# A first stage re-ordered: loads in order of use, normalisations on ScalarE, two norms in one scale, the weight split later

## The chip, the cores and the metric

The kernel runs on one core of one Trainium2 chip. The metric is the device time of one execution in microseconds (us). Five engines matter: TensorE (PE in the profile, PEld its weight loads), VectorE (DVE), ScalarE (ACT), GpSimd (POOL), and SyncE (SP), which issues most of the loads.

## The reference

Two layers, each a cross-attention and a feed-forward part, are applied to x, 16 batches of 128 tokens by 256 features in float32. The change lies at the very start, in the first cross-attention and in the two norms that lead to the self-attention after it:

```python
def _layernorm(x, axis=-1, eps=1e-05):
    m = jnp.mean(x, axis=axis, keepdims=True)
    v = jnp.var(x, axis=axis, keepdims=True)
    return (x - m) / jnp.sqrt(v + eps)
...
x = x + _L0_xattn_ref(_layernorm(x), ctx_2048, mask_BxS2_bk0)   # softmax(x @ ctx.T / 16, masked) @ ctx
x = x + _L0_ffn_ref(_layernorm(x), L0_ffn_ln1_w, ...)
...
def rmsnorm(x, w):                                              # first thing in _L0_ffn_ref
    v = jnp.mean(jnp.square(x), axis=-1, keepdims=True)
    return x * jax.lax.rsqrt(v + 1e-6) * w
h = rmsnorm(y, ln1_w)                                           # y = _layernorm(x); then h @ wq, h @ wk, h @ wv
```

So after the first cross-attention each token's row is layer-normalised to y, which is the residual of what follows, and y is normalised once more by its root mean square to h, which goes into the projections. The mean square of y is v / (v + eps) with the variance v of the row, so both scales can be had from the one variance.

## The kernel before, in words

The program is a row of stages; a stage is one `nc.Block`, with an instruction list per engine, and ends in a barrier of all engines. The first stage is `phase_a` (lines 71 to 350), the second `phase_attention` (from line 352; its split matmuls are recorded under the helper lines 793 to 795). All order inside a stage is written by hand: each engine runs its list in order, and `wait_ge` on semaphores ties the lists together.

`phase_a` treats the 16 tiles (batches) in four groups of four, and VectorE's statistics in two halves of eight tiles.

- **Loads.** SP issues four X loads, one per group (line 118), then the context by rows, `ctxn` (119), then two pairs' attention weights in one load (120). ACT's queue issues the mask (185), the small vector ln1 (186) and the transposed context `ctxT`, 2 MB (187).
- **POOL** builds the identity and the causal mask, turns the mask into a bias (138) once the mask and ln1 are there, waits for the weights (140), and splits them: two copies to the reduced format (142), two subtractions for the low part (145).
- **VectorE** computes for a half: `bn_stats` per tile (280), `bn_aggr` (283), variance plus epsilon (285), and the reciprocal square root by `rsqrt_steps` (54 to 63), ten small dependent instructions, each waiting on the one before through `link`. Then it normalises the eight tiles itself, x minus mean times root (328). This is done for both halves, then the valid flags are reduced from the mask (332), then come the row maxima of the first two groups' scores (290). `finish(g)` (293) scales the readout and adds it to X (302). After `finish(1)` comes `normalise(0)` (307): the statistics of the new X, Y by eight tensor_scalar operations (312), and a second root for the root mean square (314 to 318). `finish(2)`, `finish(3)` and `normalise(1)` follow, and last the low part of the transposed h, `hT_lo` (347).
- **ACT** copies transposed tiles from PSUM (`act_lnT`, 153), does the exponentials (161), copies the transposed probabilities (168), then scales Y to h (`act_h`, 180) and writes the high part of the transposed h (199).
- **PE** turns the normalised tiles (208), computes the scores and adds the mask bias (221, 224), turns the probabilities (232), reads out the context (242), in a pipeline of one step per group, and last turns h (260).

The order of ACT's list in the kernel before:

```python
for i in range(GROUPS + 2):
    for step, g in ((act_lnT, i), (act_exp, i - 1), (act_pT, i - 2)):
        if 0 <= g < GROUPS:
            step(act, g)
act.wait_ge(small_in, 32)
act_h(act, 0)
```

and of PE's: `(pe_turn_x, i), (pe_scores, i - 1), (pe_turn_p, i - 2), (pe_av, i - 3)`.

Of the kernel before, what the change touches and what calls it, by code (L numbers as in the profile page):

```python
# [9 lines left out]
ALU = mybir.AluOpType  # L10
# [4 lines left out]
P = 128  # L15
# [55 lines left out]
def phase_a(nc, e, ins, w, mw, fw):  # L71
# [5 lines left out]
    with ExitStack() as ctx:  # L77
# [3 lines left out]
        def sem(name):  # L81
# [11 lines left out]
        va, rs, rr, nt, nu, nmax, sums, rec = (  # L93
            sb(n, [P, BATCHES]) for n in ("va", "rs", "rr", "nt", "nu", "nmax", "sums", "rec"))
# [9 lines left out]
        ctx_in, ctxT_in, small_in, w_in = sem("ctx_in"), sem("ctxT_in"), sem("small_in"), sem("w_in")  # L104
        zeroed, ident_done, consts, bias_done, w_hi = (sem(n) for n in ("zeroed", "ident", "consts", "bias", "w_hi"))
        chain, valid_done, ln_ready, ln_out, x_turned, lnT_out = (
            sem(n) for n in ("chain", "valid_done", "ln_ready", "ln_out", "x_turned", "lnT_out"))
        scores_done, max_done, exp_done, pT_done, pT_out, av_done, x_added = (
            sem(n) for n in ("scores", "max", "exp", "pT_done", "pT_out", "av", "x_added"))
        y_ready, rms_ready, h_in, h_turned, h_hi, h_lo = (  # L110
            sem(n) for n in ("y_ready", "rms_ready", "h_in", "h_turned", "h_hi", "h_lo"))

        with nc.Block() as block:  # L113
            @block.sync
            def _(sp):
                for g in range(GROUPS):
                    tiles = slice(g * GROUP, (g + 1) * GROUP)
                    sp.dma_start(e.X[:, tiles], ins["x"][tiles].rearrange("b p d -> p b d")).then_inc(x_in[g], 16)
                sp.dma_start(ctxn[:], ins["ctx"].rearrange("b p d -> p b d")).then_inc(ctx_in, 16)
                sp.dma_start(w.raw[:], ins["w_attn"][:, 0:2]).then_inc(w_in, 16)  # L120

            @block.gpsimd
            def _(pool):
# [46 lines left out]
            def act_h(act, g):  # L170

                act.wait_ge(y_ready, g // 2 + 1)
                act.wait_ge(rms_ready, g // 2 + 1)
# [10 lines left out]
            def _(act):  # L184
                act.dma_start(mask8[:], ins["mask"].rearrange("b m -> (b m)").partition_broadcast(P)).then_inc(small_in, 16)
                act.dma_start(w.ln1[:], ins["ln1"]).then_inc(small_in, 16)
                act.dma_start(ctxT, ins["ctxT"].rearrange("(k p) t -> p k t", p=P)).then_inc(ctxT_in, 16)
# [23 lines left out]
            def pe_scores(pe, g):  # L211
                pe.wait_ge(lnT_out, KT * g + KT)
                if g == 0:
                    pe.wait_ge(ctxT_in, 16)
                    pe.wait_ge(bias_done, 1)
# [49 lines left out]
            def _(ve):  # L265
# [7 lines left out]
                def statistics(half, last):  # L273

                    tiles = range(half * HALF_TILES, (half + 1) * HALF_TILES)
                    cols = slice(half * HALF_TILES, (half + 1) * HALF_TILES)
                    for t in tiles:
                        if last is not None and t % GROUP == 0:
# [5 lines left out]
                    link(done)  # L284
                    link(ve.tensor_scalar(va[:, cols], mv[:, cols, 1], LN_EPS, None, ALU.add))
                    rsqrt_steps(ve, link, va[:, cols], rs[:, cols], nt[:, cols], nu[:, cols], last)
# [19 lines left out]
                def normalise(half):  # L306

                    cols = slice(half * HALF_TILES, (half + 1) * HALF_TILES)
                    ve.wait_ge(x_added, 2 * half + 2)
                    statistics(half, None)  # L310
                    for t in range(half * HALF_TILES, (half + 1) * HALF_TILES):
# [1960 lines left out]
```

## Time and profile before

| | |
|---|---|
| time, median of 3 runs | 1747.74 us (1747.59 to 1748.08) |
| profiled execution, first to last instruction (span) | 1742.8 us |
| the profiled execution's own time | not listed; the median is 4.94 us above its span |
| PE busy | 1557.5 us, 89% of the span |
| VectorE busy | 924.6 us, 53% |
| POOL busy | 687.6 us, 39% |
| ACT busy | 611.2 us, 35% |
| first stage | from 0 to about 103.2 us |

The span runs from the first to the last instruction of one execution. Busy times are averages over stages with different limits, so a change in one stage has to be read from the instructions of that stage: the timeline shows them in order of time, neighbours of one kind on one engine merged into one row with their count, and in brackets the idle time ahead of them with what ended it. A merged row gives its start and the time from there to the end of its last instruction.

### The profile page before, as it was taken

What the parts mean: (1) busy time and instruction counts of PE and PEld (TensorE: products, weight loads), DVE (VectorE), ACT (ScalarE), POOL (GpSimd) and SP (SyncE); (2) the same over time, 40 slices, a digit from 0 to 9 for tenths busy, and PEclk for the clock granted to TensorE, in tenths of its full rate; (3) what the DMA queues carried; (4) which work ended last, traced back from release to release, by engine and by line L of the source; (5) the groups of instructions that cost most, each with busy time, mean ns of one, the idle gap of its engine ahead of it and who ended that gap; (6) DMA issues with size and microseconds to landing.
All of it is one profiled execution on the core that took longest, in us unless ns stands there. A gap on an engine that the chain in (4) does not pass through costs nothing. (4 is left out here: it accounts for less than half of the span.)

```text
span 1742.8 us, 25938 instructions
## 1 busy us (share of the span) xinstructions
PE 1557.5 (89%) x9584; PEld 1348.2 (77%) x9584; DVE 924.6 (53%) x1700; ACT 611.2 (35%) x1821; POOL 687.6 (39%) x535
## 2 busy tenths in 40 slices
PE   2579999999999868999999999968999999578887
PEld 2469999989999857777777777756899998467776
DVE  6543443333346755333333333455666666599995
ACT  0334444444444432222222222233555555211111
POOL 4114430421335521272726354241444443165654
PEclk9779999999999968999999999979999999788888
DMA  5020110010000010010100100040000000000000
GB/s 199 1 102 1 73 49 1 1 50 1 1 1 1 1 54 1 1 54 1 53 0 22 31 0 0 0 172 2 2 1 2 0 1 1 0 4 10 9 12 15
DMA packets 13899, 40.43 MB, mean 23 GB/s; under 512 B 1648, under 2 KB 8112, under 8 KB 12144
## 3 DMA queue, kind: packets, MB, share of 16 engines
q1 hardware_dynamic: 12960, 36.43, 6.1%
q10 hardware_dynamic: 848, 2.76, 0.4%
q8 instruction: 60, 0.98, 0.2%
q14 instruction: 31, 0.25, 0.0%
HBM read 37.09 MB, written 2.10 MB: 22 GB/s over the span
## 5 line engine op out<-in xcount | busy, mean ns | idle before, releaser
L1034 POOL TENSOR_TENSOR in_lo<-inner,in_hi 128x512 fp32r<-128x512 f32 x100 | 128.4, 1284 | 295.8 <-ACT in_hi L993 295.8
L1017 DVE TENSOR_TENSOR gated<-m_bank,silu 128x512 f32<-128x512 f32 x100 | 69.1, 691 | 280.1 <-PE m_bank L795 279.1
L601 POOL TENSOR_TENSOR b_prob<-b_prob,b_rec 128x512 f32<-128x512 f32 x64 | 66.7, 1042 | 304.8 <-DVE b_rec L570 304.8
L988 ACT ACTIVATE silu<-m_bank 128x512 f32<-128x512 f32 x100 | 59.7, 598 | 354.5 <-PE m_bank L795 354.5
L793 PE MATMUL m_bank<-m_hT_hi,m_hi 128*128 128x512 f32 x400 | 158.3, 396 | 0.1
L794 PE MATMUL m_bank<-m_hT_lo,m_hi 128*128 128x512 f32 x400 | 157.6, 394 | 0.0
L795 PE MATMUL m_bank<-m_hT_hi,m_lo 128*128 128x512 f32 x400 | 157.2, 393 | 0.0
L515 ACT ACTIVATE b_prob<-b_prob,b_nmax 128x128 f32<-128x128 f32 x256 | 99.3, 389 | 85.6 <-DVE b_nmax L564 85.6
L793 PE MATMUL m_bank<-m_hi,in_hi 128*128 128x256 f32 x400 | 122.1, 305 | 0.2 <-POOL in_lo L1034 0.2
L1567 ACT ACTIVATE t_prob<-t_bank,t_nmax 128x128 f32<-128x128 f32 x256 | 90.3, 368 | 90.6 <-DVE t_nmax L1641 90.6
L795 PE MATMUL m_bank<-m_hi,in_lo 128*128 128x256 f32 x400 | 111.7, 279 | 0.0
L794 PE MATMUL m_bank<-m_lo,in_hi 128*128 128x256 f32 x400 | 111.5, 279 | 0.0
L793 PE MATMUL b_ring<-hT_hi,w_hi 128*128 128x512 f32 x256 | 106.5, 416 | 2.8 <-PEq L113 2.5
L1674 POOL TENSOR_TENSOR t_q<-t_q,t_rot 64x512 f32<-64x512 f32 x64 | 89.1, 1391 | 44.7 <-DVE t_q L1601 38.4
L795 PE MATMUL b_ring<-hT_hi,w_lo 128*128 128x512 f32 x256 | 101.1, 395 | 0.0
L794 PE MATMUL b_ring<-hT_lo,w_hi 128*128 128x512 f32 x256 | 100.5, 393 | 0.0
L560 DVE TENSOR_TENSOR b_prob<-b_sc,causal 128x512 f32<-128x512 f32 x64 | 44.2, 691 | 105.3 <-PE b_sc L442 105.0
L533 DVE COPY v<-b_ring 128x512 f32<-128x512 f32 x64 | 44.3, 692 | 94.4 <-PE b_ring L795 94.4
L793 PEld LDWEIGHTS m_bank<-m_hi,in_hi 128*128 128x128 f32 x400 | 74.9, 187 | 24.7 <-issue 24.2
L795 PEld LDWEIGHTS m_bank<-m_hT_hi,m_lo 128*128 128x128 f32 x400 | 76.0, 190 | 16.6
L1681 POOL TENSOR_TENSOR t_prob<-t_prob,t_rec 128x512 f32<-128x512 f32 x32 | 33.3, 1041 | 138.6 <-DVE t_rec L1612 138.6
L793 PEld LDWEIGHTS m_bank<-m_hT_hi,m_hi 128*128 128x128 f32 x400 | 76.3, 191 | 13.2 <-ACT silu L988 0.5
(307 smaller groups left out, 4593.7 us busy)
## 6 DMA issues: line engine op xcount, KB each, us to landing
m_raw<-in_w_moe SPq DMA_DIRECT2D x20, 448.0 KB, 3.5
w_raw<-in_w_attn SPq DMA_DIRECT2D x6, 1024.0 KB, 5.2
fw_raw<-in_w_ffn SPq DMA_DIRECT2D x1, 3072.0 KB, 10.5
fw_raw<-in_w_moe SPq DMA_DIRECT2D x5, 448.0 KB, 9.3
X<-in_x SPq DMA_DIRECT2D x4, 512.0 KB, 13.4
fw_raw<-in_ctxT ACTq DMA_DIRECT2D x1, 2048.0 KB, 12.3
a_ctxn<-in_ctx SPq DMA_DIRECT2D x1, 2048.0 KB, 19.2
w_raw<-in_w_attn SPq DMA_DIRECT2D x1, 2048.0 KB, 17.2
```

Of the source, the lines that this page charges most:

```text
L515: act.activation(prob[:, h, b], prob[:, h, b], ACT.Exp, bias=nmax[:, j % 2, h, b:b + 1], accum_out=sums[:, j % 2, h, b:b + 1]).then_inc(ex ...
L533: ve.tensor_copy(v[:, j % 2, t:t + 2].rearrange("p t c -> p (t c)"), ring[u % RING][:]).then_inc(v_out, 1)
L560: ve.tensor_tensor(prob[:, h], sc_ps[h][:].rearrange("p (b m) -> p b m", b=GROUP), w.causal[:].unsqueeze(1).broadcast_to([P, GROUP, P]), A ...
L601: pool.tensor_tensor(prob[:, h], prob[:, h], over_groups(rec[:, j % 2, h]), ALU.mult).then_inc(norm_done, 1)
L793: pe.matmul(out, l_hi, r_hi, start=start, stop=False, skip_group_check=True)
L794: pe.matmul(out, l_hi, r_lo, start=False, stop=False, skip_group_check=True)
L795: return pe.matmul(out, l_lo, r_hi, start=False, stop=stop, skip_group_check=True)
L988: act.activation(silu[:, i % 2], g_ps[i % 2][:], ACT.Silu).then_inc(silu_done, 1)
L1017: ve.tensor_tensor(gated[:, par], u_ps[par][:], silu[:, par], ALU.mult).then_inc(gated_done, 1)
L1034: pool.tensor_tensor(in_lo[:, i % RING], inner[:, i % 2], in_hi[:, i % RING].bitcast(F32), ALU.subtract).then_inc(in_lod, 1)
L1567: act.activation(prob[:, i % 2, h, b], sc_ps[h][:, b * P:(b + 1) * P], ACT.Exp, bias=nmax[:, i % 2, h, b:b + 1], accum_out=sums[:, i % 2, ...
L1674: pool.tensor_tensor(q[rows, i % 2, h], q[rows, i % 2, h], rot[rows, :], ALU.add).then_inc(q_sum, 1)
```

## The change

Five things are done in `phase_a`.

1. **Loads.** `ctxT` moves from ACT's queue to SP's and is cut in two; SP's order becomes X of groups 0 and 1, the first half of ctxT, X of groups 2 and 3, the second half, then ctxn, then the weights in two loads.
2. **Input normalisation.** VectorE only computes root and shift (minus mean times root); ACT normalises the tiles, `Identity` with scale and bias, in its own list, a group ahead of `act_lnT`. The valid reduce moves between the two halves of VectorE's statistics.
3. **One scale.** After the cross-attention, both roots come from one run of `rsqrt_steps` on 16 columns: 1/sqrt(v + eps) for Y and 1/sqrt((1 + e2) v + eps e2) for h, and ACT makes h from X rather than from Y.
4. **Y on POOL.** The eight Y operations per half move from VectorE to POOL.
5. **Weight split.** The high part is copied by ACT after the softmax's last copy, the low part is subtracted by POOL between the two halves of Y.

```diff
@@ loads @@
-                for g in range(GROUPS):
-                    tiles = slice(g * GROUP, (g + 1) * GROUP)
-                    sp.dma_start(e.X[:, tiles], ins["x"][tiles].rearrange("b p d -> p b d")).then_inc(x_in[g], 16)
+                for half in range(2):
+                    for g in (2 * half, 2 * half + 1):
+                        tiles = slice(g * GROUP, (g + 1) * GROUP)
+                        sp.dma_start(e.X[:, tiles], ins["x"][tiles].rearrange("b p d -> p b d")).then_inc(x_in[g], 16)
+                    cols = slice(half * HALF_TILES * P, (half + 1) * HALF_TILES * P)
+                    sp.dma_start(ctxT[:, :, cols], ins["ctxT"][:, cols].rearrange("(k p) t -> p k t", p=P)).then_inc(ctxT_in[half], 16)
                 sp.dma_start(ctxn[:], ins["ctx"].rearrange("b p d -> p b d")).then_inc(ctx_in, 16)
-                sp.dma_start(w.raw[:], ins["w_attn"][:, 0:2]).then_inc(w_in, 16)
+                for n in range(2):
+                    sp.dma_start(w.raw[:, n], ins["w_attn"][:, n]).then_inc(w_in[n], 16)
@@ POOL @@
+            def pool_y(pool, half):
+                pool.wait_ge(scales_ready, half + 1)
+                for t in range(half * HALF_TILES, (half + 1) * HALF_TILES):
+                    pool.tensor_scalar(e.Y[:, t], e.X[:, t], mv[:, t, 0:1], rs2[:, 0, t:t + 1], ALU.subtract, ALU.mult)
-                pool.wait_ge(w_in, 16)
-                for n in range(2):
-                    pool.tensor_scalar(w.hi[:, n], w.raw[:, n], 1.0, None, ALU.mult).then_inc(w_hi, 1)
+                pool_y(pool, 0)
                 for n in range(2):
                     pool.wait_ge(w_hi, n + 1)
                     pool.tensor_tensor(w.lo[:, n], w.raw[:, n], w.hi[:, n].bitcast(F32), ALU.subtract)
+                pool_y(pool, 1)
@@ ACT @@
+            def act_normal(act, g):
+                act.wait_ge(ln_ready, g // 2 + 1)
+                if g >= 2:
+                    act.wait_ge(x_turned, g - 1)
+                for b in range(GROUP):
+                    t = g * GROUP + b
+                    last = act.activation(xn[:, g % 2, b], e.X[:, t], ACT.Identity, scale=rs[:, t:t + 1], bias=shift[:, t:t + 1])
+                last.then_inc(ln_out, 1)
+            def act_weights(act, n):
+                act.wait_ge(w_in[n], 16)
+                act.activation(w.hi[:, n].rearrange("p a k c -> p (a k c)"), w.raw[:, n].rearrange("p a k c -> p (a k c)"),
+                               ACT.Copy).then_inc(w_hi, 1)
...
-                    last = act.activation(xn[:, g % 2, b], e.Y[:, t], ACT.Copy, scale=rr[:, t:t + 1])
+                    last = act.activation(xn[:, g % 2, b], e.X[:, t], ACT.Identity, scale=rs2[:, 1, t:t + 1],
+                                          bias=shift2[:, t:t + 1])
...
+                act_normal(act, 0)
                 for i in range(GROUPS + 2):
+                    if i + 1 < GROUPS:
+                        act_normal(act, i + 1)
...
+                act_weights(act, 0)
                 act_h(act, 0)
+                act_weights(act, 1)
@@ VectorE @@
+                def normalise_input(half):
+                    cols = slice(half * HALF_TILES, (half + 1) * HALF_TILES)
+                    statistics(half, True)
                     link(ve.tensor_scalar(va[:, cols], mv[:, cols, 1], LN_EPS, None, ALU.add))
+                    rsqrt_steps(ve, link, va[:, cols], rs[:, cols], nt[:, cols], nu[:, cols])
+                    ve.scalar_tensor_tensor(out=shift[:, cols], in0=mv[:, cols, 0], scalar=-1.0, in1=rs[:, cols], op0=ALU.mult,
+                                            op1=ALU.mult).then_inc(ln_ready, 1)
@@ normalise(half) @@
-                    for t in range(half * HALF_TILES, (half + 1) * HALF_TILES):
-                        done = ve.tensor_scalar(e.Y[:, t], e.X[:, t], mv[:, t, 0:1], rs[:, t:t + 1], ALU.subtract, ALU.mult)
-                    done.then_inc(y_ready, 1)
-                    link(ve.tensor_tensor(nt[:, cols], rs[:, cols], rs[:, cols], ALU.mult))
-                    link(ve.tensor_tensor(nt[:, cols], nt[:, cols], mv[:, cols, 1], ALU.mult))
-                    link(ve.tensor_scalar(va[:, cols], nt[:, cols], RMS_EPS, None, ALU.add))
-                    rsqrt_steps(ve, link, va[:, cols], rr[:, cols], ...)
+                    ve.tensor_scalar(va2[:, 0, cols], mv[:, cols, 1], LN_EPS, None, ALU.add)
+                    link(ve.tensor_scalar(va2[:, 1, cols], mv[:, cols, 1], 1.0 + RMS_EPS, LN_EPS * RMS_EPS, ALU.mult, ALU.add))
+                    rsqrt_steps(ve, link, va2[:, :, cols], rs2[:, :, cols], nt2[:, :, cols], nu2[:, :, cols])
+                    ve.scalar_tensor_tensor(out=shift2[:, cols], in0=mv[:, cols, 0], scalar=-1.0, in1=rs2[:, 1, cols],
+                                            op0=ALU.mult, op1=ALU.mult).then_inc(scales_ready, 1)
-                for half in range(2):
-                    statistics(half, lambda instruction: instruction.then_inc(ln_ready, 1))
-                    ve.wait_ge(ln_ready, half + 1)
-                    for g in (2 * half, 2 * half + 1):
...
-                            done = ve.tensor_scalar(xn[:, g % 2, b], e.X[:, t], mv[:, t, 0:1], rs[:, t:t + 1], ...)
+                normalise_input(0)
                 ve.wait_ge(small_in, 32)
-                ve.tensor_reduce(valid[:], mask8[:]..., X_AXIS, ALU.max).then_inc(valid_done, 1)
+                link(ve.tensor_reduce(valid[:], mask8[:]..., X_AXIS, ALU.max))
+                normalise_input(1)
                 maxima(0)
```

PE waits for each half of ctxT ahead of that half's first scores; the rest of its list is as before.

## Rows read from the trace of the kernel before

**Rows 1.** windows: stretch, us, PE, PEld, DVE, ACT, POOL busy (count), clock, DMA share, GB/s

```profile
0.00:103.20 103.20, 37.47 (x180) 32.39 (x180) 67.73 (x203) 24.90 (x69) 23.51 (x15) 0.77 0.24 84
103.20:624.00 520.80, 508.82 (x3584) 469.92 (x3584) 226.04 (x412) 237.32 (x768) 176.17 (x116) 0.99 0.06 24
```

**Rows 2.** timeline of VectorE, first half of the first stage (start us, us, engine, line)

```profile
14.24 1.40 DVE L280 BATCH_NORM_STATS2 a_st<-X 128x6 f32<-128x256 f32 x4 [5.15 <-DMA X<-in_x]
...
18.58 2.67 DVE L328 TENSOR_SCALAR a_xn<-X,a_mv,a_rs 128x256 f32<-128x256 f32 x8
...
26.80 16.93 DVE L328 TENSOR_SCALAR a_xn<-X,a_mv,a_rs 128x256 f32<-128x256 f32 x8
...
45.95 1.29 DVE L290 TENSOR_REDUCE a_nmax<-a_bank 128x4 f32<-128x512 f32 x2
```

**Rows 3.** timeline of POOL, the weight split

```profile
28.18 10.90 POOL L142 TENSOR_SCALAR w_hi<-w_raw 128x2048 fp32r<-128x2048 f32 x2 [18.36 <-DMA w_raw<-in_w_attn]
...
39.05 9.02 POOL L145 TENSOR_TENSOR w_lo<-w_raw,w_hi 128x2048 fp32r<-128x2048 f32 x2
```

**Rows 4.** timeline of VectorE and POOL around 625 us

```profile
625.55 8.70 DVE L63 SCALAR_TENSOR_TENSOR m_rs<-m_nu,m_rs 128x8 f32<-128x8 f32 x1
...
625.42 8.80 POOL L1086 TENSOR_TENSOR X<-X,Y 128x4096 f32<-128x4096 f32 x1
```

**Rows 5.** timeline of the first stage's second half and of the next stage's start

```profile
56.37 1.66 DVE L302 SCALAR_TENSOR_TENSOR X<-a_bank,a_rec,X 128x256 f32<-128x256 f32 x4 [7.77 <-PE a_bank L242]
...
70.60 2.67 DVE L312 TENSOR_SCALAR Y<-X,a_mv,a_rs 128x256 f32<-128x256 f32 x8
...
75.68 0.17 DVE L297 RECIPROCAL a_rec<-a_sums 128x4 f32<-128x4 f32 x1
...
89.07 2.67 DVE L312 TENSOR_SCALAR Y<-X,a_mv,a_rs 128x256 f32<-128x256 f32 x8
...
94.15 1.40 DVE L347 SCALAR_TENSOR_TENSOR hT_lo<-a_bank,ln,hT_hi 128x512 fp32r<-128x512 f32 x2
...
94.32 1.71 ACT L180 ACTIVATE a_xn<-Y,a_rr 128x256 f32<-128x256 f32 x4 [9.67 <-issue]
...
103.28 0.77 PE L793 MATMUL b_ring<-hT_hi,w_hi 128*128 128x512 f32 x1 [2.49 <-PEq L113]
```

**Rows 6.** windows, the first 7.4 us (columns as in rows 1)

```profile
0.00:7.40 7.40, 0.00 (x0) 0.00 (x0) 0.00 (x0) 1.28 (x1) 1.71 (x10) 1.00 0.62 172
```

**Rows 7.** timeline of ACT, the table load and the Identity form of another stage

```profile
2.19 1.28 ACT L153 ACT_TABLE_LOAD   x1 [2.19 <-issue]
...
1156.47 2.07 ACT L772 ACTIVATE k_xn<-X,k_shift,k_rs 128x256 f32<-128x256 f32 x4
```

**Rows 8.** timeline of PE and ACT, attention on the context

```profile
20.10 1.94 PE L208 MATMUL a_bank<-ident,a_xn 128*128 128x128 f32 x8 [20.10 <-DVE a_xn L328]
...
25.05 3.62 PE L221 MATMUL a_bank<-fw_raw 128*128 128x128 f32 x16
...
28.32 0.75 PE L224 MATMUL a_bank<-m_hi,ident_r 128*128 128x512 f32 x1
...
28.89 1.05 PE L208 MATMUL a_bank<-ident,a_xn 128*128 128x128 f32 x8
...
29.78 1.95 PE L221 MATMUL a_bank<-fw_raw 128*128 128x128 f32 x16
...
48.06 1.09 ACT L153 ACTIVATE fw_raw<-a_bank 128x512 f32<-128x512 f32 x2
...
54.35 1.89 PE L242 MATMUL a_bank<-a_ctxn,a_probT 128*128 128x256 f32 x8
```

**Rows 9.** groups of POOL by shape: count, busy us, mean ns of one

```profile
L138 POOL TENSOR_SCALAR m_hi<-a_mask 128x2048 fp32r<-128x2048 uint8 x1 | 1.9, 1900 | 5.2 <-DMA ln<-in_ln 5.2
...
L1354 POOL TENSOR_SCALAR k_wdq_hi<-k_wdq 128x192 fp32r<-128x192 f32 x1 | 0.7, 689 | 11.3 <-DMA k_wdq<-in_wdq 11.3
```

**Rows 10.** window at the start of the attention stage (columns as in rows 1)

```profile
103.20:107.20 4.00, 3.92 (x9) 3.14 (x10) 0.00 (x0) 0.60 (x1) 0.00 (x0) 0.50 0.75 262
```

More of the change, by code:

```diff
@@ L92, in phase_a @@
         st, mv = sb("st", [P, BATCHES, 6]), sb("mv", [P, BATCHES, 2])
-        va, rs, rr, nt, nu, nmax, sums, rec = (
-            sb(n, [P, BATCHES]) for n in ("va", "rs", "rr", "nt", "nu", "nmax", "sums", "rec"))
+        va, rs, nt, nu, shift, nmax, sums, rec = (
+            sb(n, [P, BATCHES]) for n in ("va", "rs", "nt", "nu", "shift", "nmax", "sums", "rec"))
+        va2, rs2, nt2, nu2 = (sb(n, [P, 2, BATCHES]) for n in ("va2", "rs2", "nt2", "nu2"))
+        shift2 = sb("shift2", [P, BATCHES])
         xn = sb("xn", [P, 2, GROUP, D])
@@ L103, in phase_a @@
         x_in = [sem(f"x_in{g}") for g in range(GROUPS)]
[L104 removed]
+        ctxT_in = [sem(f"ctxT_in{i}") for i in range(2)]
+        ctx_in, small_in, w_in = sem("ctx_in"), sem("small_in"), [sem(f"w_in{n}") for n in range(2)]
         zeroed, ident_done, consts, bias_done, w_hi = (sem(n) for n in ("zeroed", "ident", "consts", "bias", "w_hi"))
[L106 to L107 removed]
+        chain, ln_ready, ln_out, x_turned, lnT_out = (
+            sem(n) for n in ("chain", "ln_ready", "ln_out", "x_turned", "lnT_out"))
         scores_done, max_done, exp_done, pT_done, pT_out, av_done, x_added = (
             sem(n) for n in ("scores", "max", "exp", "pT_done", "pT_out", "av", "x_added"))
[L110 to L111 removed]
+        scales_ready, h_in, h_turned, h_hi, h_lo = (
+            sem(n) for n in ("scales_ready", "h_in", "h_turned", "h_hi", "h_lo"))
         with nc.Block() as block:
@@ L271, in link, with statistics @@
                     ve.wait_ge(chain, links[0])
-                def statistics(half, last):
+                def statistics(half, arriving):
                     tiles = range(half * HALF_TILES, (half + 1) * HALF_TILES)
-                    cols = slice(half * HALF_TILES, (half + 1) * HALF_TILES)
                     for t in tiles:
-                        if last is not None and t % GROUP == 0:
+                        if arriving and t % GROUP == 0:
                             ve.wait_ge(x_in[t // GROUP], 16)
@@ L316, in normalise @@
-                    link(ve.tensor_scalar(va[:, cols], nt[:, cols], RMS_EPS, None, ALU.add))
-                    rsqrt_steps(ve, link, va[:, cols], rr[:, cols], nt[:, cols], nu[:, cols],
-                                lambda instruction: instruction.then_inc(rms_ready, 1))
-                for half in range(2):
-                    statistics(half, lambda instruction: instruction.then_inc(ln_ready, 1))
-                    ve.wait_ge(ln_ready, half + 1)
-                    for g in (2 * half, 2 * half + 1):
-                        if g >= 2:
-                            ve.wait_ge(x_turned, g - 1)
-                        for b in range(GROUP):
-                            t = g * GROUP + b
-                            done = ve.tensor_scalar(xn[:, g % 2, b], e.X[:, t], mv[:, t, 0:1], rs[:, t:t + 1],
-                                                    ALU.subtract, ALU.mult)
-                        done.then_inc(ln_out, 1)
+                    statistics(half, False)
@@ L331, in _ @@
+                normalise_input(0)
                 ve.wait_ge(small_in, 32)
-                ve.tensor_reduce(valid[:], mask8[:].rearrange("p (b m) -> p b m", b=BATCHES), X_AXIS, ALU.max).then_inc(valid_done, 1)
-                ve.wait_ge(valid_done, 1)
+                link(ve.tensor_reduce(valid[:], mask8[:].rearrange("p (b m) -> p b m", b=BATCHES), X_AXIS, ALU.max))
+                normalise_input(1)
                 maxima(0)
```

9 lines of the change are left out of this document (3 added, 6 removed).

## The prediction

> **What bounds the kernel now.** I began with the windows by stage. Each stage ends in a barrier of all engines. The first ends with the PE start at 103.28 us; what it takes is paid in full. The attention stage after it is TensorE's: PE is busy 508.8 of 520.8 us, so nothing in it can give back or swallow what the first stage wins. In the first stage PE is busy 37.5 of 103.2 us and VectorE 67.7 [rows 1]. So the question is a chain of waits, not a sum of busy time.
>
> The timeline of VectorE shows the chain's first half. It waits for the second input load until 14.24. The eight normalisations of the first half take 2.67 us, the same eight of the second half 16.93 us [rows 2], and this second stretch lies beside POOL's weight split, two operations of 5.45 us and two of 4.5 [rows 3]. So VectorE's SBUF-to-SBUF operation is held while POOL works, and gets one turn between two POOL instructions. That is not only so for long operations: an eight-element scalar_tensor_tensor of the same reciprocal square root took 8.70 us beside one POOL instruction of 8.80 [rows 4]. In the second half the chain runs through VectorE: normalising Y and computing the second root take 75.68 - 70.60 = 5.08 us in the first half and 94.15 - 89.07 = 5.08 in the second, both on the path [rows 5].
>
> **The front, up to finish(0), now at 56.37** [rows 5]. *Loads.* SP's queue now carries two X loads (1.05 MB) first; the 0.26 MB mask on ACT's queue runs beside them, and the 2 MB of context that competed there are moved behind them on SP's. In the first 7.40 us the engines moved 172 GB/s, 1.27 MB [rows 6], so 1.31 MB are in at about 7.6. Bounds: 6.5 (fewer issues before it) and 14.24 (nothing gained). X loads 2 and 3, both context halves, ctxn and the weights wait on the same queue, but the total of bytes is unchanged and each is used later than it lands: the weights landed at 28.2 before [rows 3] and are wanted near 47.
>
> *VectorE.* From the load to the ready root 18.58 - 14.24 = 4.34 [rows 2], plus one link of 0.2 for the shift (13 links fill the 5.08 less eight Y operations of 2.67): 12.15. POOL's mask bias lies there and may hold one link for some tenths. *ACT* normalises a group with Identity in 2.07 [rows 7]: 14.25. The same rows hold a table load of 1.28. Whether Identity and Exp share a table no row shows; bounds are 0 and five reloads, 6.4. I take 0, as the Identity row came without a load.
>
> *PE and the rest* [rows 8]. Turn 1.94 (16.25); lnT 1.09 behind the second normalisation (17.5); turn of group 1 (19.45); scores at the slow pace 3.62 + 0.75 less overlap, 4.0 (23.5). Meanwhile VectorE does the valid reduce, 45.95 - 43.73 = 2.2 [rows 2], and the second half's root, 26.80 - 21.25 + 0.2 = 5.75, done at 20.15: ACT's group 2 goes 20.2 to 22.3, lnT, queued behind its wait, to 23.4, the maxima (0.65) are done at 24.15, exponentials (48.06 - 46.60 = 1.45) at 25.7, group 3 at 27.8, lnT at 28.9. PE, by then at the fast pace, turns groups 2 and 3 in 1.05 and scores in 1.95 + 0.4: turn at 29.0, scores 30.05 to 32.4, turn of probabilities to 33.0, readout 1.89 to 34.9. So finish(0) starts at 35.0 instead of 56.37: **-21.4**. If PE stayed slow it would be 2.5 later; if it were fast from the start 3 earlier. The old 16 us wait behind POOL is gone because the split comes later, and VectorE no longer does these operations at all.
>
> **The middle.** From finish(0) to the first root 70.60 - 56.37 = 14.23 [rows 5], plus 0.4 (second variance, shift): scales ready at 49.6. Finish(2) then follows at once: **-5.1** of Y and second root, +0.4. POOL's subtractions are queued behind its new wait for these scales. ACT's two weight copies (eight times an Identity of 0.52, 4.2 each at the very most) lie before and between its waits for the first scales and for PE's turns; even so late the first is there before POOL subtracts, from 56.6: nothing on the path.
>
> Finish(2) to the second scales, unheld: 89.07 - 75.68 = 13.39 [rows 5] plus 0.4, at 63.4, again **-5.1** behind it. But POOL now works there: eight Y operations from 49.7, then two subtractions of 9.02 in all [rows 3]. A 256-element POOL tensor_scalar is not in the trace. Bounds: 1.90 x 256/2048 = 0.24 by the uint8 form, and about 1.5 if each of its two operations costs the 0.69 of the float form with 192 elements [rows 9]. I take 0.69 + 64 x 2.66 ns = 0.86, from the nearest row in type and size and the 5.45 per 2048 of rows 3. POOL is then busy until 49.7 + 6.9 + 9.0 = 65.6. VectorE reaches the two variance operations at 63.4 - 2.6 = 60.8, in the two subtractions, and is held as in rows 2 and 4 until 65.6. Thirteen links later, at 68.2, the scales are ready: **+4.8**. POOL's last eight Y operations then end at 75.1, beside the tail.
>
> **The tail.** From ACT's start 94.32 to the attention stage's first matmul 103.28 is 8.96 [rows 5]; two Identity groups cost 2.07 - 1.71 = 0.36 more each: **+0.7**. The hT_lo operations read PSUM and one SBUF tile; I cost their neighbourhood to POOL at nothing, as the mechanism above is shown for SBUF operands only. Start of attention 68.25 + 8.96 + 0.7 = 77.9 instead of 103.28.
>
> **Sum:** -21.4 - 5.1 - 5.1 + 0.8 + 4.8 + 0.7 = -25.3 us. Against the profiled execution's span that is 1742.8 - 25.3 = 1717.5; the median of the runs is 4.9 above that span, so 1747.74 - 25.3 = **1722.4**.
>
> **Rivals.**
> 1. *VectorE isn't held in the second root*, because its eight-element links slip between POOL's instructions. For it: each gap let one through in rows 2. Against: the 8.70 of rows 4, and thirteen links for one gap. Then -30.1: 1717.6.
> 2. *POOL's Y operations run at the rate of the uint8 form*, some 0.35 each: POOL is free at 61.5, the hold costs 0.7 instead of 4.8: 1718.3. For it the uint8 row, against it both float forms, 5.45 for 2048 elements and 0.69 for 192 [rows 3, 9]. The Trainium skill, page "GPSIMD Engine Reference", section "Engine selection", says that one-input operations on GpSimd run at about line rate; by that rule the sum would be this rival's. The float tensor_scalar of this trace, 5.45 us for 2048 elements, disagrees with it.
> 3. *POOL becomes the end of the stage*: at 1.5 each the subtractions end at 70.7, the scales come at 73.3 and the last Y at 85.3, after the tail: 1730.0.
> 4. *The order of the loads brings nothing*, X1 landing at 14.24 as before: +6.6, 1729.0.
> 5. *Slower*: at the attention stage's start the granted clock is 0.50 for 4.0 us [rows 10] and then 0.99 on the mean. The slow pace is 1.94 against 1.05 for eight turns, so a microsecond there loses 0.46. If the denser first stage left the clock low for long, 63 us at 0.50 would eat all 25.3 and 3.5 more; at 70 us the time is 1752. Nothing in the profile speaks for such a stretch: the clock rose within 4 us of dense work.
>
> **Chances.** Forecast 0.55, rival 1 0.14, rival 2 0.14, rival 3 0.08, rival 4 0.04, slower 0.03, no change 0.02 (several small terms wrong at once). A measurement of this kernel can tell about 0.2%, 3.5 us, from no change. All but the last two cases are faster by more: faster 0.95, same 0.02, slower 0.03. Range: from rival 1 with PE fast from the start, 1714, to rival 3 and a little, 1731.
>
> **What would show it.** In the new profile: X1's statistics start near 7.6; eight ACT operations of 2.07 per four stand where VectorE's 16.93 stood; finish(0) starts near 35; POOL's Y operations take 0.86 each; one variance operation of the second root shows about 4 us beside w_lo; the attention stage starts near 78. The prediction is wrong if those small operations show 0.17 each while POOL subtracts, if Exp and Identity swap tables, or if POOL ends last.

## The result, and the profile after

The changed kernel takes 1723.91 us, the median of four runs (1722.38 to 1726.72); the kernel before took 1747.91 us (four runs, 1747.59 to 1748.41, the three of the table of before among them). The ratio is 0.9853 with a 95% interval from 0.9832 to 0.9874: 24 us less. Forecast were 1722.4 us and a range from 1714 to 1731, so the sign, the size and the range held. The working behind them held less evenly, and the experiments found three versions faster than both kernels: all three take POOL's weight split away from the second root.

The first view is the windows of the first stage, of the attention stage, and of two short stretches inside the attention stage. Columns are as in [rows 1].

```profile
0.00:81.10 81.10, 35.57 (x180) 30.35 (x180) 47.03 (x151) 37.80 (x87) 31.79 (x29) 0.80 0.30 107
81.10:602.00 520.90, 511.52 (x3584) 472.58 (x3584) 224.23 (x400) 237.43 (x768) 176.06 (x116) 0.99 0.06 24
...
340.00:344.80 4.80, 2.85 (x25) 2.66 (x25) 0.10 (x1) 1.19 (x2) 2.04 (x2) 1.00 0.32 87
344.80:348.20 3.40, 3.40 (x12) 2.83 (x12) 2.82 (x5) 0.91 (x5) 0.00 (x0) 0.51 0.47 195
```

The stage ends at 81.1 us instead of 103.2 [rows 1]. VectorE's busy time in it fell from 67.7 to 47.0 us, ACT's rose from 24.9 to 37.8, POOL's from 23.5 to 31.8: the work was moved, not saved. VectorE's figures count as busy the time in which an operation is held, some 14.3 us before and 7.4 after. The second window here and in [rows 1] was cut at a round time, so 520.9 and 520.8 us are not the attention stage's length. It ends where VectorE, behind the barrier, starts on the next stage. These are that row of the kernel before and that of the changed one:

```profile
622.66 0.64 DVE L728 BATCH_NORM_AGGREGATE m_mv<-stats 128x2 f32<-128x6 f32 x8 [0.33 <-PEq L632]
...
602.91 0.64 DVE L754 BATCH_NORM_AGGREGATE m_mv<-stats 128x2 f32<-128x6 f32 x8 [0.33 <-PEq L658]
```

So the attention stage took 519.38 us before (from 103.28) and 521.78 us in the changed kernel (from 81.13): in this execution it swallowed 2.40 us of what the first stage won.

The next view is the timeline of the changed kernel's first stage, all engines, in order of time: start, duration, engine, line, operation, and in brackets the idle time ahead with what ended it.

```profile
8.05 2.93 DVE L311 BATCH_NORM_STATS2 a_st<-X 128x6 f32<-128x256 f32 x8 [8.05 <-DMA X<-in_x]
...
14.10 4.04 ACT L166 ACTIVATE a_xn<-X,a_shift,a_rs 128x256 f32<-128x256 f32 x8 [11.11 <-DVE a_shift L323]
...
21.25 3.27 PE L253 MATMUL a_bank<-fw_raw 128*128 128x128 f32 x16
...
22.13 2.07 ACT L166 ACTIVATE a_xn<-X,a_shift,a_rs 128x256 f32<-128x256 f32 x4 [2.75 <-DVE a_shift L323]
...
24.28 0.48 PE L256 MATMUL a_bank<-m_hi,ident_r 128*128 128x512 f32 x1
...
30.09 1.06 PE L239 MATMUL a_bank<-ident,a_xn 128*128 128x128 f32 x8 [1.25 <-ACT fw_raw L180]
...
35.47 1.66 DVE L340 SCALAR_TENSOR_TENSOR X<-a_bank,a_rec,X 128x256 f32<-128x256 f32 x4 [6.06 <-PE a_bank L274]
...
49.85 0.17 DVE L353 SCALAR_TENSOR_TENSOR a_shift<-a_mv,a_rs 128x8 f32<-128x8 f32 x1
...
50.12 9.65 POOL L133 TENSOR_SCALAR Y<-X,a_mv,a_rs 128x256 f32<-128x256 f32 x8 [39.94 <-DVE a_shift L353]
...
52.18 0.16 DVE L336 TENSOR_TENSOR a_rec<-a_rec,a_valid 128x4 f32<-128x4 f32 x1
...
59.73 8.95 POOL L156 TENSOR_TENSOR w_lo<-w_raw,w_hi 128x2048 fp32r<-128x2048 f32 x2
...
60.50 0.64 DVE L314 BATCH_NORM_AGGREGATE a_mv<-a_st 128x2 f32<-128x6 f32 x8
...
61.18 7.52 DVE L350 TENSOR_SCALAR a_va<-a_mv 128x8 f32<-128x8 f32 x1
...
71.10 2.08 ACT L206 ACTIVATE a_xn<-X,a_shift,a_rs 128x256 f32<-128x256 f32 x4 [12.14 <-DVE a_shift L353]
...
71.17 9.63 POOL L133 TENSOR_SCALAR Y<-X,a_mv,a_rs 128x256 f32<-128x256 f32 x8 [2.49 <-DVE a_shift L353]
...
79.06 1.41 DVE L373 SCALAR_TENSOR_TENSOR hT_lo<-a_bank,ln,hT_hi 128x512 fp32r<-128x512 f32 x2 [0.76 <-ACT hT_hi L230]
...
81.13 0.76 PE L819 MATMUL b_ring<-hT_hi,w_hi 128*128 128x512 f32 x1 [2.82 <-PEq L116]
```

Read downwards, this is the chain. The statistics of the first eight tiles run in one piece from 8.05 us, where the second load held half of them until 14.24 [rows 2]. ACT normalises the second half in 2.07 us a group, where VectorE's 16.93 us for two groups stood [rows 2]. finish(0) starts at 35.47 instead of 56.37 [rows 5]. Both scales of the first half are ready at 50.0, and those of the second at 71.1. In between stands the one bad row of the stage: **an eight-element tensor_scalar that took 7.52 us**, from 61.18 to 68.70, beside POOL's two subtractions, which end at 68.68. ACT waits 12.14 us for what comes out of it. At the end POOL's last Y is done at 80.80, a third of a microsecond behind VectorE's last row (80.47), and PE starts at 81.13.

The stage is 22.15 us shorter (103.28 - 81.13), while the profiled execution of the changed kernel has a span of 1724.9 us (its own time 1726.72, the longest of the four), 17.9 less than before's. The rest of the program took 1643.8 us here against 1639.5, with its code unchanged, and 2.4 of these 4.3 us lie in the attention stage. Of before's profiled execution only the span is on record. In every run with both, the time is 1.8 to 1.9 us above the span, so that execution was some 3 us faster than before's median, and its 1639.5 us are on the short side. The last row of the windows goes with the longer attention stage: for 3.4 us of the attention stage the granted clock is 0.51, the lower of TensorE's two levels (1.2 GHz), behind a stretch in which PE was busy 2.85 of 4.80 us at 1.00. The answering stretches of the kernel before, later by the 22.1 us, are both at 1.00, with PE busy 3.37 of 4.90 us in the first of them:

```profile
362.00:366.90 4.90, 3.37 (x30) 3.18 (x29) 0.20 (x1) 1.19 (x2) 2.30 (x2) 1.00 0.27 64
366.90:370.30 3.40, 3.39 (x18) 2.54 (x17) 3.11 (x6) 1.30 (x7) 0.00 (x0) 1.00 0.54 227
```

Of the ten profiled programs of this study only the changed kernel and vector_normalises (below) have such a dip near 345 us, and their attention stages are the two longest, 521.78 and 521.67 us, against 519.4 to 520.7 in the others. In all ten the rest took between 1637.6 and 1645.8 us, in no order with the first stage's length. So below a first stage is judged by PE's first matmul of the attention stage, and a whole kernel by its ratio and its times. The kernel before, measured again beside the experiments, took 1745.85 to 1754.45 us (nine runs on each of two chips, medians 1752.65 and 1749.32), so ratios with different bases are compared only where the times agree.

### The profile page after: what moved, and what is told of

The parts are those of the page before. It is cut to its first block and busy times, and to the rows that moved or that the text cites. A ratio compares the mean times of both kernels' runs of the same rounds, so it can differ in the third digit from the quotient of the medians.

```text
span 1724.9 us, 25921 instructions
## 1 busy us (share of the span) xinstructions
PE 1561.4 (91%) x9584; PEld 1352.9 (78%) x9584; DVE 901.8 (52%) x1648; ACT 624.7 (36%) x1839; POOL 696.0 (40%) x549
```

## The experiments

Each edit is on the changed kernel, unless another base is named. The start of the attention stage is 81.13 us in the changed kernel and 103.28 in the one before.

### The weight split ahead of the tail: weights_early

The two copies of the weights go between ACT's steps of the softmax, and POOL subtracts before it waits for any scale.

```diff
@@ ACT @@
+                        if step is act_exp and i in (3, 4):
+                            act_weights(act, i - 3)
...
-                act_weights(act, 0)
                 act_h(act, 0)
-                act_weights(act, 1)
@@ POOL @@
-                pool_y(pool, 0)
                 for n in range(2):
                     pool.wait_ge(w_hi, n + 1)
                     pool.tensor_tensor(w.lo[:, n], w.raw[:, n], w.hi[:, n].bitcast(F32), ALU.subtract)
+                pool_y(pool, 0)
                 pool_y(pool, 1)
```

> ACT copies the weights' high part in its waits for the third and the fourth maxima (from about 33 and 40 us), and POOL subtracts before the first scales instead of between the two halves of Y. Theory (VectorE's second variance operation was held 7.5 us by POOL's two subtractions): that operation takes 0.17 us, the second scales are ready near 63.7 instead of 71.0, POOL's last Y ends near 73.5, the attention stage starts near 73.8 instead of 81.1, the time falls by about 7 us to 1717. Rival A (the hold is no matter of the neighbour but of what the operation reads): 7.5 us again, no change. Rival B (POOL ends the stage by itself): the scales come early but the stage still ends by POOL's 9.65 us of Y behind them, start 73.8 as well, with ACT and VectorE done some tenths earlier.

The timeline of POOL, VectorE and PE of this kernel:

```profile
35.15 4.52 POOL L155 TENSOR_TENSOR w_lo<-w_raw,w_hi 128x2048 fp32r<-128x2048 f32 x1 [24.41 <-ACT w_hi L171]
...
42.09 4.51 POOL L155 TENSOR_TENSOR w_lo<-w_raw,w_hi 128x2048 fp32r<-128x2048 f32 x1 [2.42 <-ACT w_hi L171]
...
61.64 0.17 DVE L350 TENSOR_SCALAR a_va<-a_mv 128x8 f32<-128x8 f32 x1
...
64.27 9.63 POOL L133 TENSOR_SCALAR Y<-X,a_mv,a_rs 128x256 f32<-128x256 f32 x8 [4.03 <-DVE a_shift L353]
...
74.23 0.77 PE L819 MATMUL b_ring<-hT_hi,w_hi 128*128 128x512 f32 x1 [2.82 <-PEq L116]
```

The same tensor_scalar takes 0.17 us, the stage ends 6.90 us earlier, and the kernel takes 1716.41 us (1712.64 to 1716.84) against 1752.65 for the kernel before, measured beside it: ratio 0.979 [0.9774, 0.9806]. Its interval lies below that of the change as made, 0.9832 to 0.9874, and so do its times: the slowest of its five runs is 5.5 us below the fastest of the changed kernel. So the 7.5 us row was on the path, and the subtraction's place caused it. Rival B came true beside the theory: POOL's last Y ends at 73.90, and PE starts 0.33 behind it, as in the changed kernel.

### Only the second subtraction moved: second_sub_last

```diff
-                pool_y(pool, 0)
                 for n in range(2):
+                    pool_y(pool, n)
                     pool.wait_ge(w_hi, n + 1)
                     pool.tensor_tensor(w.lo[:, n], w.raw[:, n], w.hi[:, n].bitcast(F32), ALU.subtract)
-                pool_y(pool, 1)
```

> Only POOL's order is changed: Y of half 0, first subtraction, Y of half 1, second subtraction. Theory (the hold lasts as long as POOL's subtractions stand in a row): VectorE's variance operation starts at 61.2 and ends with the first subtraction at about 64.2, a hold of 3 instead of 7.5; the second scales come near 66.6; POOL then does Y until 76.3 and the second subtraction until 80.8, so the attention stage still starts near 81.1. Rival (the hold is set by something else, an instruction of ACT or a load): 7.5 us as before.

Timeline of POOL, VectorE and PE:

```profile
59.97 4.49 POOL L156 TENSOR_TENSOR w_lo<-w_raw,w_hi 128x2048 fp32r<-128x2048 f32 x1
...
61.20 3.30 DVE L349 TENSOR_SCALAR a_va<-a_mv 128x8 f32<-128x8 f32 x1
...
76.56 4.49 POOL L156 TENSOR_TENSOR w_lo<-w_raw,w_hi 128x2048 fp32r<-128x2048 f32 x1
...
81.39 0.77 PE L818 MATMUL b_ring<-hT_hi,w_hi 128*128 128x512 f32 x1 [7.29 <-PEq L116]
```

The hold shrinks from 7.52 to 3.30 us and ends with the one subtraction beside it (64.50 and 64.46). The start of the attention stage does not move: now POOL's second subtraction ends last, at 81.05. A single run gave 1720.85 us, 0.2% from the changed kernel, which the spread of the rest of the program covers. The stage had two ends close together: take away VectorE's and POOL's is left.

### The split back at its old place: split_old_place

Everything else of the change stays; POOL makes both parts of the weights when they land, as before.

```diff
@@ ACT @@
-                act_weights(act, 0)
                 act_h(act, 0)
-                act_weights(act, 1)
@@ POOL @@
-                pool_y(pool, 0)
+                for n in range(2):
+                    pool.wait_ge(w_in[n], 16)
+                    pool.tensor_scalar(w.hi[:, n], w.raw[:, n], 1.0, None, ALU.mult).then_inc(w_hi, 1)
                 for n in range(2):
                     pool.wait_ge(w_hi, n + 1)
                     pool.tensor_tensor(w.lo[:, n], w.raw[:, n], w.hi[:, n].bitcast(F32), ALU.subtract)
+                pool_y(pool, 0)
                 pool_y(pool, 1)
```

> One part undone: POOL copies and subtracts the weights as soon as they have landed, as in the kernel before, and ACT copies none. Theory (the old place cost time only because VectorE normalised the input there, and the readout's operations, with one operand in PSUM, are not held): finish(0) stays at 35.5, POOL is done with the split near 45 to 48, nothing holds the second root, the attention stage starts near 74, 7 us earlier than with the split moved. Rival (POOL beside the chain costs as much as before, whatever VectorE does there): the readout of finish(0) is held, finish(0) is 5 to 16 us later, the stage starts between 86 and 97.

Timeline of POOL, VectorE and PE:

```profile
26.01 10.70 POOL L155 TENSOR_SCALAR w_hi<-w_raw 128x2048 fp32r<-128x2048 f32 x2 [16.07 <-DMA w_raw<-in_w_attn]
...
29.02 0.64 DVE L337 TENSOR_TENSOR a_rec<-a_rec,a_valid 128x4 f32<-128x4 f32 x1
...
36.67 8.98 POOL L158 TENSOR_TENSOR w_lo<-w_raw,w_hi 128x2048 fp32r<-128x2048 f32 x2
...
37.75 0.17 DVE L336 RECIPROCAL a_rec<-a_sums 128x4 f32<-128x4 f32 x1
...
37.95 3.25 DVE L337 TENSOR_TENSOR a_rec<-a_rec,a_valid 128x4 f32<-128x4 f32 x1
...
42.02 1.66 DVE L341 SCALAR_TENSOR_TENSOR X<-a_bank,a_rec,X 128x256 f32<-128x256 f32 x4 [0.81 <-PE a_bank L275]
...
73.52 0.76 PE L820 MATMUL b_ring<-hT_hi,w_hi 128*128 128x512 f32 x1 [2.82 <-PEq L116]
```

Ratio 0.9798 [0.9779, 0.9818], median 1715.18 us (1712.89 to 1718.28; the changed kernel's runs begin at 1722.38). The start at 73.52 is the theory's 74, far from the rival's 86. **The old place of the split costs nothing that shows once VectorE no longer normalises the input**: finish(0) came at 35.58, against 35.47 in the changed kernel. Beside the subtractions one product of four elements a row is held, 3.25 us, but its reader, finish(1), waits for PE until 42.02 anyway. What the split holds in this stretch has slack. The second root, in the place that the change chose, had none.

### The kernel before with one wait: before_split_waits

The base is the kernel before. POOL waits with the split until VectorE has normalised all tiles; no work is moved between engines.

```diff
                 pool.wait_ge(w_in, 16)
+                pool.wait_ge(ln_out, GROUPS)
```

> The kernel before with one wait more: POOL starts its weight split only when the input's four groups are normalised. Nothing else is changed. Theory (16.93 us were a hold of 14.3): the second half's eight normalisations take 2.7 us, finish(0) comes at about 42 instead of 56.4, the attention stage starts near 89 instead of 103.3, the time falls by 14 to 1733.5: more than half of the whole change by one wait. Rival (the wait only moves the hold to the first root after the cross-attention, which then meets the subtractions): finish(0) at 42, but the first root is held by 4 to 9 us, start 93 to 98.

Timeline of VectorE, POOL and PE:

```profile
27.35 2.67 DVE L329 TENSOR_SCALAR a_xn<-X,a_mv,a_rs 128x256 f32<-128x256 f32 x8
...
30.18 10.70 POOL L143 TENSOR_SCALAR w_hi<-w_raw 128x2048 fp32r<-128x2048 f32 x2 [19.89 <-DVE a_xn L329]
...
42.08 1.66 DVE L303 SCALAR_TENSOR_TENSOR X<-a_bank,a_rec,X 128x256 f32<-128x256 f32 x4 [7.19 <-PE a_bank L243]
...
89.01 0.77 PE L794 MATMUL b_ring<-hT_hi,w_hi 128*128 128x512 f32 x1 [2.49 <-PEq L113]
```

The 16.93 us of [rows 2] become 2.67, finish(0) moves from 56.37 to 42.08, the stage ends at 89.01. So **14.27 of the change's 22.15 us are had by this one wait**, and the start lies outside the rival's 93 to 98. The whole kernel is at 0.9919 [0.9903, 0.9936].

### The loads as before: old_loads

X in four loads ahead of everything on SP's queue, both halves of ctxT on ACT's, all else as changed.

```diff
-                for half in range(2):
-                    for g in (2 * half, 2 * half + 1):
...
-                    sp.dma_start(ctxT[:, :, cols], ins["ctxT"][:, cols].rearrange("(k p) t -> p k t", p=P)).then_inc(ctxT_in[half], 16)
+                for g in range(GROUPS):
...
+                for half in range(2):
+                    cols = slice(half * HALF_TILES * P, (half + 1) * HALF_TILES * P)
+                    act.dma_start(ctxT[:, :, cols], ins["ctxT"][:, cols].rearrange("(k p) t -> p k t", p=P)).then_inc(ctxT_in[half], 16)
```

> The changed kernel with the loads issued as before: four X loads, ctxn and the weights on SP's queue, the transposed context on ACT's. Theory (the order brought the second X load from 14.2 to 8 us, but the first-half statistics then run in one piece behind it): the second load is in at 14.2, the first root is ready at 18.8 instead of 14.0, everything behind it moves by 4.8, the attention stage starts near 86 instead of 81.1. Rival (PE and the softmax set the pace behind, or the hold by POOL absorbs it): finish(0) within 2 us of 35.5.

Timeline of VectorE and PE:

```profile
13.72 1.41 DVE L311 BATCH_NORM_STATS2 a_st<-X 128x6 f32<-128x256 f32 x4 [4.03 <-DMA X<-in_x]
...
39.14 1.66 DVE L340 SCALAR_TENSOR_TENSOR X<-a_bank,a_rec,X 128x256 f32<-128x256 f32 x4 [5.58 <-PE a_bank L274]
...
65.03 8.46 DVE L350 TENSOR_SCALAR a_va<-a_mv 128x8 f32<-128x8 f32 x1
...
85.92 0.77 PE L819 MATMUL b_ring<-hT_hi,w_hi 128*128 128x512 f32 x1 [2.83 <-PEq L116]
```

In the changed kernel the order of the loads is worth 4.8 us of the stage (85.92 - 81.13): 3.7 are there by finish(0), and 0.9 come from the hold, which lasts 8.46 instead of 7.52. A single run gave 1729.71 us.

### Two roots again: two_roots

The base is split_old_place, where nothing is held in the second half. The second root runs by itself again, after the first, from the same variance.

```diff
-                    ve.tensor_scalar(va2[:, 0, cols], mv[:, cols, 1], LN_EPS, None, ALU.add)
+                    link(ve.tensor_scalar(va2[:, 0, cols], mv[:, cols, 1], LN_EPS, None, ALU.add))
+                    rsqrt_steps(ve, link, va2[:, 0, cols], rs2[:, 0, cols], nt2[:, 0, cols], nu2[:, 0, cols])
                     link(ve.tensor_scalar(va2[:, 1, cols], mv[:, cols, 1], 1.0 + RMS_EPS, LN_EPS * RMS_EPS, ALU.mult, ALU.add))
-                    rsqrt_steps(ve, link, va2[:, :, cols], rs2[:, :, cols], nt2[:, :, cols], nu2[:, :, cols])
+                    rsqrt_steps(ve, link, va2[:, 1, cols], rs2[:, 1, cols], nt2[:, 1, cols], nu2[:, 1, cols])
```

> On the version with the split at its old place, whose attention stage started at 73.5: the two reciprocal square roots after the cross-attention run one after the other again, ten links of 0.2 more per half. Theory (both halves' roots lie on the path): +2.1 per half, start near 77.7. Rival (the second half's alone counts, since ACT and PE have time between the halves): start near 75.6.

Timeline of VectorE and PE; the two L353 rows are the starts of the added roots:

```profile
48.42 0.17 DVE L351 TENSOR_SCALAR a_va<-a_mv 128x8 f32<-128x8 f32 x1
...
50.64 0.17 DVE L353 TENSOR_SCALAR a_va<-a_mv 128x8 f32<-128x8 f32 x1
...
66.34 0.17 DVE L353 TENSOR_SCALAR a_va<-a_mv 128x8 f32<-128x8 f32 x1
...
78.81 0.76 PE L821 MATMUL b_ring<-hT_hi,w_hi 128*128 128x512 f32 x1 [2.85 <-PEq L116]
```

The stage ends 5.29 us later than in its base (73.52), of which 0.82 came earlier, from finish(1) (42.84 against 42.02). The edit is not the cause of these: split_old_y_vector below, with its base's code up to there, has finish(1) at 42.90. So joining the roots is worth some 4.5 us, both halves together, and the rival's one half is refuted. From one variance to the next lie 2.22 us (50.64 - 48.42).

### VectorE normalises the input again: vector_normalises

```diff
-                act_normal(act, 0)
...
-                    if i + 1 < GROUPS:
-                        act_normal(act, i + 1)
...
-                    ve.scalar_tensor_tensor(out=shift[:, cols], in0=mv[:, cols, 0], scalar=-1.0, in1=rs[:, cols], op0=ALU.mult,
-                                            op1=ALU.mult).then_inc(ln_ready, 1)
+                    for g in (2 * half, 2 * half + 1):
+                        if g >= 2:
+                            ve.wait_ge(x_turned, g - 1)
+                        for b in range(GROUP):
+                            t = g * GROUP + b
+                            done = ve.tensor_scalar(xn[:, g % 2, b], e.X[:, t], mv[:, t, 0:1], rs[:, t:t + 1],
+                                                    ALU.subtract, ALU.mult)
+                        done.then_inc(ln_out, 1)
```

> The changed kernel with the input's normalisation back on VectorE, 0.33 a tile, nothing else undone: POOL's split is late, so it holds nothing there. Theory (ACT takes 0.52 a tile and queues lnT behind it, VectorE 0.33 but delays its own second half; the gain of the move lay in the hold, which the late split removes by itself): finish(0) at about 36.4 instead of 35.5, start near 82. Rival (16 tiles off VectorE's chain are worth their 5.3 us): finish(0) near 41, start near 86.5.

Timeline of VectorE and PE:

```profile
8.63 1.40 DVE L308 BATCH_NORM_STATS2 a_st<-X 128x6 f32<-128x256 f32 x4 [8.63 <-DMA X<-in_x]
...
25.07 2.67 DVE L325 TENSOR_SCALAR a_xn<-X,a_mv,a_rs 128x256 f32<-128x256 f32 x8
...
82.11 0.77 PE L822 MATMUL b_ring<-hT_hi,w_hi 128*128 128x512 f32 x1 [2.85 <-PEq L116]
```

Without the split beside it, VectorE's second half takes the 2.67 us of its first. The stage ends 0.98 us later, and the first load was 0.58 later itself (8.63 against 8.05). Moving the normalisation to ACT, the part with the most new code, is worth between 0.4 and 1 us as long as the split is late. With the split at its old place it should be worth far more, since there VectorE's own normalisation took 16.93 us [rows 2], while with ACT's finish(0) stayed at 35.58 (split_old_place). That is argued: no run has the changed kernel with just these two put back. A single run gave 1727.7 us.

### Y on VectorE, behind the scales: split_old_y_vector

The base is split_old_place; Y returns to VectorE, but behind finish(2) and behind the second low part of h (`own_y(half)` waits for the half's scales and does its eight operations), and ACT writes the high part of h for two groups before it makes the next h.

```diff
@@ POOL @@
-                pool_y(pool, 0)
-                pool_y(pool, 1)
@@ VectorE @@
                     finish(g)
+                    if g == 2:
+                        own_y(0)
...
                                                 op1=ALU.subtract).then_inc(h_lo, 1)
+                    if g == 1:
+                        own_y(1)
@@ ACT @@
-                    if g + 1 < GROUPS:
-                        act_h(act, g + 1)
+                    if g == 0:
+                        act_h(act, 1)
+                    if g == 2:
+                        act_h(act, 2)
+                        act_h(act, 3)
```

> The version with the split at its old place (start 73.5), with Y back on VectorE in two of its waits (after the third readout, and between the low parts of the transposed h), and ACT writing the second group's high part before the second scales instead of behind them. Theory (Y is free in those waits, the stage then ends with the chain of h alone, 1.2 us shorter): start near 72.2, time 1 us below that version's. Rival (Y's eight operations delay the third readout's follower or the low parts): start 74 to 75.

Timeline of VectorE and PE:

```profile
52.96 2.66 DVE L361 TENSOR_SCALAR Y<-X,a_mv,a_rs 128x256 f32<-128x256 f32 x8
...
66.15 2.67 DVE L361 TENSOR_SCALAR Y<-X,a_mv,a_rs 128x256 f32<-128x256 f32 x8
...
72.18 0.76 PE L830 MATMUL b_ring<-hT_hi,w_hi 128*128 128x512 f32 x1 [2.49 <-PEq L116]
```

Y fits into VectorE's gaps: the stage ends 1.34 us before that of split_old_place. Not all of that is Y's. In the base VectorE was done at 72.87 and POOL's last Y at 73.19, so Y off POOL can bring some 0.3; the other microsecond goes with ACT's new order, which shortens the chain of h. The run changes both at once and doesn't part them. In the time of the whole kernel this can't be told: 1715.59 us (1714.13 to 1715.99), ratio 0.9798 [0.9776, 0.9819] against 0.9798 [0.9779, 0.9818].

## Why the prediction was right, and where it was off

**The mechanism.** Right in kind: the attention stage passed most of the gain on, the split moved off the input's normalisation, and one variance operation of the second root was held by the subtraction instead. weights_early shows that by its absence, and second_sub_last by halving it. Rival 1, links that slip between POOL's instructions, is refuted by the 7.52 us. Two things came otherwise than stated. The held operation did not get its turn between the two subtractions, at 64.2, but ran across both. And "nothing in it can give back or swallow what the first stage wins" did not hold to the microsecond: the attention stage took 2.4 us more in the profiled execution, with the dip of the clock.

Of the three signs by which the prediction was to be called wrong, two did not come, and one did: POOL ends last, by 0.3 us.

**The front** (-21.4 forecast, -20.90 measured, finish(0) 35.47 for 35.0). The loads were said to be in at 7.6 and were at 8.05; the first half's statistics then ran whole, not half done, which had been left out, and the root was ready at 14.1 rather than 12.15. PE made most of it good: the first scores with their mask bias took 3.5 us (21.25 to 24.76) for the 4.0 allowed, and began before the turn ahead of them was done. From the last turn, at 30.09, to finish(0) 5.4 us passed where the forecast had 6.0 (29.0 to 35.0). Rival 4, that the order of loads brings nothing, is refuted by old_loads. No second table load stands in ACT's rows: Identity beside Exp cost 0, as taken.

**The middle.** Scales ready 14.55 us after finish(0) starts (35.47 to 50.02), forecast 14.6.

**The term that was mis-sized** is POOL's Y operation: "I take 0.69 + 64 x 2.66 ns = 0.86". It took 9.65 / 8 = 1.21 us, within the stated bounds of 0.24 and 1.5 but nearer the upper one. The row of 192 elements does one arithmetic step with a constant, this one does two with per-row operands, and the trace of before has no float row of that form. Which of the two differences makes the price no run here separates. Eight of them are 2.75 us more. From there the rest follows: subtractions done at 68.68 for 65.6, hold 7.5 for 4.8 us, scales at 71.1 for 68.2.

Rival 2, Y at the rate of the uint8 form, falls with the same row. The Trainium skill, page "GPSIMD Engine Reference", section "Engine selection", calls one-input operations on GpSimd about line rate; 1.21 us here stands against 2.67 / 8 = 0.33 us for the same operation on VectorE, 3.6 times as long.

**The tail and rival 3.** From ACT's start of the last h to VectorE's last row and PE: with VectorE's end at 80.47 PE would have started at 80.8 (in the kernel before it started 0.32 behind it, 103.28 - 101.55 - 1.41), 9.7 us after 71.10; forecast 9.66. POOL's last Y ended at 80.80 and PE started 0.33 after that. So rival 3 came true by 0.3 us, through the 1.21. The hT_lo rows, 1.41 us at 79.06 as in the kernel before, were not held by POOL beside them, as taken.

**Sum.** 0.4 (first scales at 50.02 for 49.6) + 2.75 (Y) - 0.3 (subtractions and links a little shorter than taken) + 0.3 (POOL last) make the 3.2 us between 77.9 and 81.13. That the time came within 1.5 us of the forecast all the same is luck. Between the medians it fell by 23.8 us (1747.74 to 1723.91), 1.7 more than the stage did, and the rest of the program differs by several us from run to run. The stage, not the time, is what the forecast can be judged on to a microsecond. One number of the prediction doesn't follow from its own working: 70 us at a loss of 0.46 each would be 32 us and a time near 1755, not 1752. Nothing rests on it.

**Where the stage's 22.15 us came from.** By runs: 14.3 for the split off the normalisation (before_split_waits), 4.8 for the loads, 4.5 for the joined roots, 0.4 to 1 for the normalisation on ACT with the split already late, less 7.4 for the new hold. By rows alone: 5.2 for Y out of the chain ahead of the scales (2 x 2.6 [rows 5]), less 0.7 for Identity and 0.3 for POOL's last Y. That makes 20.8 to 21.4. The parts overlap and were taken on different bases; some 1 us is not assigned. Two of the moves to another engine were not needed for their share: one wait on POOL takes away the hold of 14.3, and Y costs nothing on VectorE when it comes behind the scales (split_old_y_vector).

**Rival 5**, a low clock for long, did not come: the attention stage's granted clock is 0.99 in both kernels.

## What to carry to other kernels

When one engine's work holds another's, first move or delay the holder alone: here one wait brought 14.3 of 22.2 us. The change took away the same hold twice, by moving the normalisation and by moving the split; after the one, the other was worth 1 us at most, or cost 7. A piece moved out of one chain lands beside another, so look for a stretch in which the neighbour waits for a third engine anyway; the split was free beside the softmax and cost 7 us beside the second root. And price an operation on a new engine by a row with the same number of arithmetic steps and the same kind of operands, not by the nearest size alone; where the trace has none, as here, carry both bounds into the sum.

## What the runs showed of the hardware that was not expected

- **Which operations are held depends on their operands.** Beside POOL's subtraction a tensor_scalar took 7.52 us and an SBUF product 3.25, but bn_aggr took its usual 0.64 for eight at 60.50, a reciprocal 0.17 at 37.75, and finish(1), which reads PSUM, 1.66 at 42.02. The prediction's "VectorE's SBUF-to-SBUF operation is held while POOL works" was too wide. The Trainium skill, page "SBUF — State Buffer", section "Who interferes with whom", says that a VectorE tensor_scalar in a two-port mode and an operation with two SBUF inputs, against a GpSimd instruction that reads SBUF, contend with GpSimd, and one with at most one SBUF input outside those modes doesn't. The rows of bn_aggr, the reciprocal, the product and finish(1) agree; which mode the tensor_scalar ran in no run here shows.
- **Beside POOL's tensor_scalar a product of two SBUF tiles is not held to the end.** In the changed kernel it took 0.16 us at 52.18, within the second of POOL's Y operations (51.33 to 52.55). In split_old_place it took 0.64 at 29.02, four times as long, but POOL's copy beside it ran until 31.38. The same section has the two contend for an exclusive lock, as POOL reads SBUF there; a product that is done while POOL's instruction still runs disagrees with it. VectorE's tensor_scalars of 256 elements were held by both of POOL's forms [rows 2, 3].
- **Whether a held operation gets its turn between two back-to-back subtractions is open.** The product got it in split_old_place (37.95 to 41.20, the first subtraction ending at 41.18), and in two_roots and split_old_y_vector too (4.04 and 3.87 us, each to the end of the first). The eight-element tensor_scalar did not in the changed kernel (61.18 to 68.70, the first ending at 64.23), nor in old_loads and vector_normalises (8.46 and 7.57, each across both). But the tensor_scalars of 256 elements in [rows 2] did. No run here tells why.
- **The clock can dip in the middle of a dense stage, and not in every program**: 0.51 for 3.4 us from 344.80 in the changed kernel, with PE busy 3.40 of 3.40 there, where the kernel before has 1.00. Two of ten profiled programs have it. Over the whole program PE is busy 1561.4 us in the changed kernel, 1557.5 in the one before and 1553.8 in split_old_place, each for 9584 matmuls, so not all of the spread of the rest is this one dip.
